# Last filter taps, the next norm's root, the marks' scatter, row numbers and semaphore clears each moved in the order of a four-sequence language-model tower

## The diff under test

Five pieces of work change place, none is added or removed except one unused semaphore. The last 18 long taps (`TAP_CHUNKS[2]` to `[3]`) go from behind the bias addition to ahead of the wait for it. The next sequence's norm is split: VectorE gives the variance after the first of four selection tiles and takes the root after the second; ScalarE takes the root ahead of the copies `sim` 6 and 7 instead of behind them with `turn`, which comes after six more `down` products. The mark scatter goes ahead of the round's end, and the round's end waits for its landing. The row numbers of the sequence after next are worked out behind the first masks instead of ahead of them. SyncE clears most semaphores at the start of the next use instead of between `iter_done` and `go_on`.

```diff
--- before.py
+++ after.py
@@ -217,7 +217,7 @@
             "sel_ready", "rank_ps", "slot_ready", "marks_ready",
         ]
         scattered = sem("scattered")
-        marked, marks_begun = sem("marked"), sem("marks_begun")
+        marked = sem("marked")
         routed = sem("routed")
         table_step = sem("table_step")
         padded = sem("padded")
@@ -231,8 +231,12 @@
         S = {n: sem(n) for n in names}
         stored = sem("stored")
 
+        head_names = names[names.index("toep_in0"):names.index("gram_ps")]
         attn_names = names[names.index("gram_ps"):names.index("sim_ps")]
         peer_names = [n for n in names[names.index("sim_ps"):names.index("xz_ps")] if n not in ("up_ps", "shared_in")]
+        end_names = names[names.index("xz_ps"):names.index("slot_ready")] + ["up_ps", "shared_in"]
+        every_round = names[:names.index("toep_in0")] + names[names.index("slot_ready"):]
+        assert sorted(head_names + attn_names + peer_names + end_names + every_round) == sorted(names)
         first_ids, first_step, first_rows, first_embedded = (
             sem(n) for n in ("first_ids", "first_step", "first_rows", "first_embedded"))
         zeros_ready = sem("zeros_ready")
@@ -596,12 +600,18 @@
                 v.step(nc.vector.bn_stats(ln_part[:, t, :], src[:, t, :]))
 
         def norm_vector(dve, v, use, src, rms=False):
+            norm_begin_vector(v)
+            norm_end_vector(dve, v, use, src, rms)
+
+        def norm_begin_vector(v):
             v.settle()
             for t in range(NT):
                 v.step(nc.vector.bn_aggr(ln_mv[:, t, :], ln_part[:, t, :]))
             v.settle()
             v.step(nc.vector.tensor_scalar(ln_ve[:, 1, :], ln_mv[:, :, 1], float(D), None, ALU.mult))
             nc.vector.tensor_scalar(ln_ve[:, 0, :], ln_mv[:, :, 1], 1e-5, None, ALU.add).then_inc(S["ln_var"], 1)
+
+        def norm_end_vector(dve, v, use, src, rms=False):
             dve.wait_ge(S["ln_std"], use + 1)
             v.link(nc.vector.reciprocal(ln_r[:, :], ln_sd[:, 0, :]))
             if rms:
@@ -1140,13 +1150,12 @@
 
         def attn_vector(dve, v, b, ahead):
             V = nc.vector
-            if ahead:
-                ids_vector(dve, v, S["ids_in"], S["rows_ready"])
-
             for t in range(NT):
                 dve.wait_ge(S["gram_ready"], 2 * (t // 2) + 2)
                 v.link(V.tensor_tensor(U_m[:, t], M_T[:, t], spread(level_mask[:, 0, :], 1, H), ALU.mult))
                 V.tensor_tensor(U_m[:, t], spread(ident[:, :], 1, H), U_m[:, t], ALU.subtract).then_inc(S["u0_ready"], 1)
+            if ahead:
+                ids_vector(dve, v, S["ids_in"], S["rows_ready"])
 
             def short_tap(tap):
                 v.settle()
@@ -1319,16 +1328,18 @@
             yield from (("sim", n) for n in (4, 5))
             yield from (("down", n) for n in range(6, 12))
             if ahead:
+                yield "norm", 0
+            yield from (("sim", n) for n in (6, 7))
+            yield from (("down", n) for n in range(12, 18))
+            if ahead:
                 yield "turn", 0
-            yield from (("sim", n) for n in (6, 7))
-            yield from (("down", n) for n in range(12, 16))
             for n in range(6):
-                yield from (("down", 16 + 2 * n + k) for k in range(2))
+                yield from (("down", 18 + 2 * n + k) for k in range(2))
                 if ahead:
                     yield "qkv", n
             if ahead:
                 yield "beta", 0
-            yield from (("down", n) for n in range(28, XC))
+            yield from (("down", n) for n in range(30, XC))
 
         def peer_vector(dve, v, b, ahead):
             V = nc.vector
@@ -1342,8 +1353,10 @@
             for t in range(NT):
                 if t == 1 and ahead:
                     embed_vector(dve, v, S["embedded"], 0)
+                    norm_begin_vector(v)
+                if t == 2 and ahead:
                     dve.wait_ge(S["turn_ps"], 2 * KD)
-                    norm_vector(dve, v, 1, emb)
+                    norm_end_vector(dve, v, 1, emb)
                 dve.wait_ge(S["sim_ready"], 2 * t + 2)
                 segs = [(c // PH, c % PH, sim[:, t % 2, c, :]) for c in range(2 * PH)]
                 for p, h, x in segs:
@@ -1509,8 +1522,9 @@
                                    B[2 + n % 2][:, :].rearrange("p (h k) -> p h k", h=PH)).then_inc(S["sim_ready"], 1)
                 elif kind == "embed":
                     embed_scalar(act, S["embedded"], 0)
+                elif kind == "norm":
+                    norm_scalar(act, 1)
                 elif kind == "turn":
-                    norm_scalar(act, 1)
                     turn_scalar(act, xT_next, 2, 4, 5)
                 elif kind == "qkv":
                     qkv_scalar(act, n)
@@ -1870,14 +1884,14 @@
             dve.wait_ge(S["marks_ready"], 1)
             v.step(V.tensor_scalar(token_no[:, :], token_no[:, :], float(T), None, ALU.add))
             V.tensor_copy(marks[:, :, :, 0].bitcast(F32), gate3).then_inc(S["marks_ready"], 1)
+            if ahead:
+                long_taps(dve, v, TAP_CHUNKS[2], TAP_CHUNKS[3])
             for half in range(2):
                 dve.wait_ge(S["bias_ps"], half + 1)
                 t2 = slice(2 * half, 2 * half + 2)
                 V.tensor_tensor(hid[:, t2, :], hid[:, t2, :], B[4 + half][:, :].rearrange("p (t c) -> p t c", t=2),
                                 ALU.add).then_inc(S["hid_out"], 1)
             dve.wait_ge(S["hid_out"], 2)
-            if ahead:
-                long_taps(dve, v, TAP_CHUNKS[2], TAP_CHUNKS[3])
             for e in range(2):
                 for t in range(NT):
                     n = NT * e + t
@@ -1897,16 +1911,12 @@
                 for k in range(TAKE):
                     nc.gpsimd.indirect_dma_start(rows_d, bass.IndirectOffsetOnAxis(ap=slot_u[:, t, k:k + 1], axis=0),
                                                  xn[:, t, :], None).then_inc(scattered, 16)
-            pool.wait_ge(scattered, (b + 1) * (16 * NT * TAKE))
             pool.wait_ge(S["marks_ready"], 2)
-
-        def scatter_marks(pool, b):
-
-            pool.sem_inc(marks_begun, 1)
             for t in range(NT):
                 for k in range(TAKE):
                     nc.gpsimd.indirect_dma_start(marks_d, bass.IndirectOffsetOnAxis(ap=slot_u[:, t, k:k + 1], axis=0),
                                                  marks[:, t, k], None).then_inc(marked, 16)
+            pool.wait_ge(scattered, (b + 1) * (16 * NT * TAKE))
             pool.wait_ge(marked, (b + 1) * (16 * NT * TAKE))
 
 
@@ -2118,24 +2128,25 @@
             eng.sem_inc(iter_done, 1)
             eng.wait_ge(go_on, round_no)
 
-        def clear_round(sp, cleared):
+        def clear_round(sp):
 
             sp.wait_ge(iter_done, 4)
-            for n in names:
-                if n not in cleared:
-                    sp.sem_clear(S[n])
+            for n in every_round:
+                sp.sem_clear(S[n])
             sp.sem_clear(iter_done)
             sp.sem_inc(go_on, 1)
 
         def sequence_sync(sp, b, ahead):
             if ahead:
                 attn_sync(sp, b)
+            for n in head_names + end_names:
+                sp.sem_clear(S[n])
             peer_sync(sp, ahead)
             moe_sync(sp, ahead)
             sp.wait_ge(iter_done, 1)
             sp.dma_start(sum_d[bass.ds(b * T, T)].rearrange("(t p) c -> p t c", p=P), hid[:, :, :])\
                 .then_inc(stored, 16)
-            clear_round(sp, attn_names + peer_names)
+            clear_round(sp)
 
         def sequence_gpsimd(pool, b, ahead):
             attn_gpsimd(pool)
@@ -2148,7 +2159,6 @@
                 pool.wait_ge(rows_in, (b + 2) * (16 * 4 * NT))
             pool.wait_ge(iter_done, 1)
             finish_sequence(pool, b + 2)
-            scatter_marks(pool, b)
 
         def sequence_tensor(pe, b, ahead):
             attn_tensor(pe)
@@ -2185,7 +2195,7 @@
             first_head_sync(sp)
             sp.wait_ge(first_rows, 4)
             sp.sem_inc(stored, 16)
-            clear_round(sp, [])
+            clear_round(sp)
             with sp.Fori(0, BATCH - 1) as b:
                 sequence_sync(sp, b, True)
             sequence_sync(sp, BATCH - 1, False)
```

## The program it belongs to

```python
h = _L0_tok_ref(x, ...)                        # embedding, scaled by 16
h = h + _L0_attn_ref(_layernorm(h), ...)       # delta rule, 64-tap long filter, gates
h = h + _L0_ffn_ref(_layernorm(h), ...)        # peer: sim, top 16 of x and y, top 16 of pairs, down, up
h = h + _L1_attn_ref(_layernorm(h), ...)       # state space
h = h + _L1_ffn_ref(_layernorm(h), ...)        # moe

# moe
shared_enc = _expert_stack(x, sW1, sb1, sW2, sb2).sum(0)
weights = jax.nn.softmax(x @ gW + gb, axis=-1)
topv, topi = jax.lax.top_k(weights, 3)
router_out = _expert_stack(x, rW1, rb1, rW2, rb2)
return shared_enc + router_enc + x

# long filter of the attention, 64 taps and more per channel
local_long = _fir_conv(v_direct, fir_long_w)
```

## The kernel as it stood

| what | value |
| --- | --- |
| time, median of three | 2648.63 us (2646.74 to 2654.69) |
| profiled execution | 2648.92 us, span 2646.8 us |
| TensorE busy (matmuls) | 2009.4 us, 76% |
| VectorE busy | 1752.8 us, 66% |
| ScalarE busy | 532.1 us, 20% |
| GpSimd busy | 400.1 us, 15% |
| mean granted TensorE clock | 0.829 of full speed |
| one issue of a mark scatter, L1908 | 48 of them, 969 ns median, 3.6 us median to landing |
| one long tap on VectorE, L829 | 248 of them, 744 ns mean; 18 of them and the sum of the halves 12.7 us before the first expert sum |

### Profiler output for the unedited kernel

How to read it: one execution, slowest core, us unless ns; L and a number is a source line. 1 busy time by engine, 2 the same in 40 slices (tenths; PEclk the granted TensorE clock), 3 DMA queues, 4 the chain that set the end, 5 groups by cost and what they waited for, 6 DMA issues and landing times. The chain is left out here.

```text
span 2646.8 us, 36918 instructions
## 1 busy us (share of the span) xinstructions
PE 2009.4 (76%) x13224; PEld 1498.2 (57%) x13224; DVE 1752.8 (66%) x5806; ACT 532.1 (20%) x947; POOL 400.1 (15%) x336
## 2 busy tenths in 40 slices
PE   5678682899695764997886828995959179869997
PEld 3676331767592333865853317675924067458886
DVE  2875679996484699984746899864848995322221
ACT  1222231022122220031222310321223001212221
POOL 2033000001340000001530000013300000134443
PEclk9588786897797885988887958977979679789998
DMA  7301011022000101040010110220001010068886
GB/s 183 62 1 20 8 44 38 32 65 56 10 9 11 28 28 65 2 96 33 2 19 12 44 64 2 64 56 9 1 8 48 8 65 33 22 148 214 215 216 157
DMA packets 158520, 145.44 MB, mean 55 GB/s; under 512 B 102238, under 2 KB 133698, under 8 KB 156242
## 3 DMA queue, kind: packets, MB, share of 16 engines
q1 hardware_dynamic: 114514, 74.24, 10.8%
q10 hardware_dynamic: 26752, 49.89, 6.2%
q0 software_dynamic: 17088, 19.10, 4.6%
HBM read 120.84 MB, written 24.46 MB: 55 GB/s over the span
## 5 line engine op out<-in xcount | busy, mean ns | idle before, releaser
L1898 POOL DMA_INDIRECT rows_d<-xn,slot_u x48 | 46.7, 973 | 1635.1 <-DVE slot_u L1868 1621.6
L1585 PE MATMUL bank<-arena 128*128 128x256 f32 x1024 | 249.7, 394 | 0.0
L1559 PE MATMUL bank<-xT,arena 128*128 128x512 f32 x512 | 232.5, 608 | 16.9 <-ACT arena L1519 16.9
L1600 PE MATMUL bank<-arena 128*128 128x32 f16 x4096 | 157.3, 192 | 68.4 <-DVE arena L1478 68.4
L1585 PEld LDWEIGHTS bank<-arena 128*128 128x128 f32 x1024 | 192.0, 195 | 23.1
L1600 PEld LDWEIGHTS bank<-arena 128*128 128x128 f16 x4096 | 152.8, 118 | 86.6 <-DVE arena L1478 62.5
L2053 DVE TENSOR_SCALAR arena<-bank,arena 128x256 f32<-128x256 f32 x76 | 37.8, 539 | 217.4 <-PE bank L1995 217.4
L1559 PEld LDWEIGHTS bank<-xT,arena 128*128 128x128 f32 x512 | 99.4, 195 | 142.6 <-issue 137.7
L829 DVE SCALAR_TENSOR_TENSOR arena<-arena,long_w 128x512 f32<-128x512 f32 x248 | 165.4, 744 | 0.1
L1306 POOL TENSOR_TENSOR arena<-arena,level_mask 128x512 f32<-128x512 f32 x96 | 126.6, 1332 | 242.6 <-ACT arena L1080 122.4
L1475 DVE TENSOR_TENSOR arena<-arena,iota_x 128x2048 f16<-128x2048 f16 x128 | 155.8, 1217 | 0.0
(11 more groups left out here) (359 smaller groups left out, 3900.9 us busy)
## 6 DMA issues: line engine op xcount, KB each, us to landing
arena<-in_W ACTq DMA_DIRECT2D x76, 512.0 KB, 4.3
arena<-in_fir_long SPq DMA_DIRECT2D x8, 2048.0 KB, 12.1
arena<-in_downT SPq DMA_DIRECT2D x64, 256.0 KB, 2.8
arena<-in_up SPq DMA_DIRECT2D x16, 1024.0 KB, 9.5
arena<-rows_d ACTq DMA_DIRECT2D x38, 256.0 KB, 3.7
arena<-in_W SPq DMA_DIRECT2D x8, 1024.0 KB, 7.8
rows_d<-arena SPq DMA_DIRECT2D x15, 256.0 KB, 3.9
arena<-in_wq SPq DMA_DIRECT2D x1, 2048.0 KB, 8.8
```

The costliest lines, as they stand in the source:

```text
L1559: last = nc.tensor.matmul(B[n % 2][:, :], tab_d[:, (n // 2) % 2, n % 2, k, :], xT[:, k, :], start=(k == 0), stop=(k == KD - 1))
L1585: last = nc.tensor.matmul(B[6 + t % 2][:, 0:D], grid[:, j, t * P:(t + 1) * P], tab_u[:, j, :], start=(j == 0), stop=(j == XC - 1))
L1600: last = nc.tensor.matmul(B[n % 4][:, t * YC:(t + 1) * YC], hx[:, t // SIDE, :, t % SIDE], hw[:, i, t // SIDE, :, t % SIDE], start=(i == 0 ...
```

## Forecast, written ahead of the run

The prediction took the waits that end last as the price, with VectorE the limit in the peer stage; 43 + 30 + 25 + 12 - 10 = 100 us gained, so 2548 us, range 2530 to 2575.

## Measured

The edit saved 3.6% of the run time.

| | before | after |
| --- | --- | --- |
| time, median | 2651.66 us (4 runs, 2646.74 to 2654.79) | 2553.46 us (4 runs, 2552.41 to 2558.82) |
| profiled execution, span | 2648.92 us, 2646.8 us | 2552.41 us, 2550.6 us |
| ratio after to before | | 0.9635, 95% interval 0.9612 to 0.9658 |
| mean granted TensorE clock | 0.829 | 0.840 |

A forecast was written before the change was run, and what follows sets the result against it.

The forecast's parts named there:

- The root of the next norm: Peer stage, three rounds with a next sequence: VectorE's 14.7 us stand filled by selections, about 14.3 us a round, 43 in all.
- The taps: End of those three rounds: TensorE's 24.8 us wait for the last 18 taps; 24 us taken, 6 more for slow matmuls.
- The marks: GpSimd's first masks: 22.9 us of TensorE waiting in three rounds, 25 us with a slow matmul restart less.
- The last round: Last round's end, without taps: GpSimd's mark scatters behind its row scatters release it 8 us later; 7 us charged.
- The allowance of 3 us for GpSimd in the other rounds: Ends of the other rounds: GpSimd should end about level with VectorE, so 3 us more taken off.
- The clears: Four round boundaries with most semaphore clears on the path: 2.5 us taken of a 4.5 us TensorE wait, so 10 us.
- the row numbers: Moving the row numbers was forecast to give 2 us.
- The strongest way to a slower time: Mark scatters land late, hold every round's release by 30 us or more, about 2665 us; slower by over 0.3%: 0.02.

## Review

### Why the prediction was right in its total, and where its terms were off

The kernel went from 2651.66 to 2553.46 us, 97 us by the ratio. Two moves make three quarters of it: the root of the next norm, 41 us of the peer stage, and the last filter taps, 34 us of the moe stage. With the norm alone put back the changed kernel was 45 us slower (2598.58 us), with the taps alone put back 37 us (2590.84 us). The forecast was 2548 us, a gain of 100, and its mechanism holds: work moved out of waits that end last. But the taps were priced too low and the marks much too high, and that the total still fits is in part luck.

- **The root of the next norm, forecast 43 us: right in size, 40.9 measured in the peer stage, with one reading wrong.** VectorE was the limit there and stood 14.7 us a round for a root that ScalarE took behind fourteen other operations, eight of them still ahead of it when the variance came. The forecast had the root asked for one selection tile earlier and taken one later. Only the second is so: VectorE hands over the variance behind the first tile in both kernels, ScalarE takes the root ahead of the copies `sim` 6 and 7 in both, and it came 14.7 us later in both. The whole gain is that VectorE does another tile (14 us) before it takes the root, with 0.94 us left of the wait. TensorE's products for the next sequence's head come later now, but when it has done them it still waits 17.0 us for VectorE, so nothing is given back.
- **The taps, forecast 30 us: mechanism right, price low.** The forecast took TensorE's wait for the taps (24.8 us in three rounds) and added 6 for a slow restart. The moe stage lost 33.9 us, and with the taps put back alone it gained 36.4, about three times the 12.0 us that 18 taps take. The waits, 7.7 us in two rounds and 9.4 in the third, understate it: TensorE's work beside the taps (3.7 us at full clock) was hardly a gain, for after a pause of 9.4 us 48 products took 13.66 us at a granted clock of 0.77, where 64 without a pause take 14.08 at 1.00.
- **The marks, forecast 25 us less 10 for GpSimd: this step failed on its larger term.** It read the wait of TensorE for GpSimd's first masks, 22.9 us in three rounds, as what the earlier scatter would give. From the gram products, the first matmuls of a round, to the first level product, the matmul that needs the masks, only 10.4 us were saved in those rounds, 8.8 of them in the last one. In all of them GpSimd's masks, set free, ran beside VectorE's masks for the same tiles, and four of VectorE's eight went from 0.69 us to 1.63 to 1.75 us. The level product waits for both engines. This is shown by the kernel in which GpSimd's masks wait for VectorE's: 2535.42 us, 18 us faster than the changed kernel, attention 621.1 us in place of 638.0. With the masks apart the three stretches were 22.5 us shorter than before, about as much as the waits, so the length of the wait was the right price for a kernel without that contention. The first round before, which follows no mark scatter, already took 15.2 us with its masks together, against 16.3 and 15.5 in the two rounds behind it, and could have told it. The Trainium skill, "SBUF — State Buffer", section "Who interferes with whom", states that a VectorE operation of two operands in SBUF contends with GpSimd's reads. The trace agrees for this shape (128x512, both operands in SBUF): 0.69 us alone, 1.63 to 1.79 beside GpSimd.
- **The last round, forecast a loss of 7 us: right in kind, and in size by luck.** There 24 scatters in a row outlast VectorE, and the release came 7.3 us later than before. With the marks behind the release in that round alone the kernel took 2544.40 us, 9 us less. The scatters alone cost 10 us there, since the same stretch also lost 3.0 us of clears, which the forecast had counted at four other boundaries only. This loss and the contention of masks leave the whole move of the marks nearly worthless: with the marks back in all rounds the kernel took 2555.07 us, 1.6 us more. The allowance of 3 us for GpSimd in the other rounds wasn't needed: the gram products followed the store there by 1.4 to 5.4 us, and by 1.3 to 5.3 with the marks back behind the release.
- **The clears, forecast 10 us, and the row numbers 2: near in sum, wrong in the split.** The four boundaries (ahead of the first round and between the rounds) became 13.0 us shorter. At the first of them all 114 clears stood in the way in place of 11, 5.6 us, and the forecast took the same 2.5 us for each. At the others 42 clears fewer gave 2.3 to 2.7 us. With the clears put back alone the kernel took 2578.62 us, 25 more, of which 16.6 lie at the boundaries and the last release; the rest came in attention, ssm, moe and the routed stage, with a lower granted clock in the last round's attention (0.82 in place of 0.85). The row numbers' move was not tried alone. In the three rounds that have them VectorE's first mask started 3.79, 4.21 and 3.79 us behind the gram products before and 3.72, 3.72 and 3.71 after, so they gave about 0.6 us.

The errors nearly cancel, and that is luck. The marks gave 3.9 us (8.4 in attention and 2.8 in the routed stage, less 7.3 at the last release) where the forecast had 15. The taps gave 3.9 us more than forecast, the clears and row numbers together 1.0 more, the root 2.1 less, and 4.5 us came in stretches that it didn't speak of (1.9 before the first head's end, where kernels differ without a cause in them, and 2.6 in the ssm stage, at a higher granted clock). The strongest way to a slower time, mark scatters that land late and hold every release, did not happen: each mark scatter was issued 1.27 us behind the one before, as in the kernel before, and landed after 3.5 us in the median (3.6 before).

### What to carry to other kernels

A wait that the critical engine has for a small result of a busy engine is worth its full length once something fills it: ask for the result one piece of work earlier than you take it, and look for such a piece on the engine that waits. Work between two dependent steps of another engine can cost about its own time rather than the wait that the profile shows, if that engine comes back slow from the pause. Before you price a wait by its length, ask what else will run when it is gone: two engines set free at the same moment can slow each other and give the gain back. A round that lacks the wait already shows what is left without it: look there first.

### What the runs showed of the hardware

- Mask operations of VectorE and GpSimd slow each other when they run at the same time. VectorE: 0.69 us alone, 1.63 to 1.79 us beside GpSimd. GpSimd: four in 6.78 us beside VectorE, 1.70 each, and six in 7.40 us alone, 1.23 each. One of each in 1.70 us is somewhat less than 0.69 and 1.23 us one after the other (1.92 us).
- A semaphore clear on SyncE costs 0.054 to 0.065 us in the move itself: 103 fewer took 5.6 us off the first boundary, 42 fewer took 2.3 to 2.7 off the others. With the clears put back the boundaries grew by 5.6 us for 103 and by 2.4 to 3.1 for 42, up to 0.075 us each.
- The granted clock differed between kernels in code that none of them changed. The last round's ssm stage took 47.1 us at 0.75 before and 44.5 us at 0.82 after; the last round's gram block of 32 products took 5.12 us after 5.27 us of idle time with the clears put back, at a granted clock of 0.50, and 2.81 after 2.13 in the changed kernel, at 1.00: the clock's two levels, 1.2 and 2.4 GHz. With the taps put back alone, though, it took 4.39 us after 2.09 us of idle time, at 0.61, so the pause right before a block doesn't settle its clock; what does was not isolated.
